# Reordering the last three layers of a four-layer kernel: keys before the query, one norm per tile, phase products in order of use, the gate's root on GpSimd

## What was changed

Linear layer: the key and value products come before the query product, the first down products come earlier, and the context of tile 0 is added before the later gated products. State space layer: the norm is taken for each tile by itself, tile 0's at the end of the linear layer's VectorE program; two gate/up pairs of the feed-forward go ahead of the transposes. Phase layer: ScalarE scales xn.0; VectorE quantizes before it takes the sums of the first tile's positions; the copy of the quantized rows goes ahead of Tanh and Sin; the second gate/up pair goes behind the gate's column; VectorE takes the phase products directly after the running sums; the gate's root is a new GpSimd function. PSUM banks are assigned anew. The ORDER table changes to match and is left out here.

```diff
         def linear_tensor(pe):
...
-            pe.matmul(bank[2][:], w("l1_WqT"), xn[1], start=True, stop=True).then_inc(pe_done, step(ap, "q.1"))
             for h in range(2):
...
+            pe.wait_ge(act_done, done(aa, "high.1"))
+            pe.wait_ge(dve_done, done(ad, "low.1"))
+            pe.matmul(bank[1][:], w("l1_WqT"), xn[1], start=True, stop=True).then_inc(pe_done, step(ap, "q.1"))
             up(2, 0)
+            pe.wait_ge(dve_done, done(ad, "kvb.0"))
+            for c in range(2):
+                ffn_down(pe, ap, ad, 1, 0, c, bank[3], c == 0, False)
             up(0, 1)
...
+            pe.wait_ge(dve_done, done(ad, "q2.1"))
             context(0)
             up(1, 1)
-            pe.wait_ge(dve_done, done(ad, "fh0.1"))
+            ffn_down(pe, ap, ad, 1, 1, 0, bank[0], True, False)
             up(2, 1)
             pe.wait_ge(dve_done, done(ad, "fh1.1"))
             context(1)
-            for c in range(3):
-                ffn_down(pe, ap, ad, 1, 1, c, bank[5], c == 0, c == 2)
+            for c in (1, 2):
+                ffn_down(pe, ap, ad, 1, 1, c, bank[0], False, c == 2)
...
         def linear_vector(dve):
...
             gated(0, 1)
             update(0)
+            context(0)
             gated(1, 1)
-            context(0)
             gated(2, 1)
+            state_norm(dve, ad, 0)
             update(1)
             context(1)
+
+        def state_norm(dve, V, t):
...
+            dve.wait_ge(dve_done, done(ad, f"x.{t}"))
+            statistics_of(dve, V, p + "bn", t)
+            for _ in spread_steps(dve, V, p, slice(4 * t, 4 * t + 4), mean_t(t), None):
+                pass
+            b, q = RT[:, 7, 0:4], RT[:, 6, 0:8]
+            count(dve.tensor_tensor(b, RT[:, 4, 0:4], RT[:, 5, 0:4], ALU.add), p + "b")
...
+            for _ in root_steps(dve, V, p, q, RY[:, 8 * t:8 * t + 8], 8):
+                pass
...
         def space_tensor(pe):
...
+            turned(0)
+            pe.wait_ge(dve_done, done(bd, "low.0"))
+            up(0, 0)
+            up(1, 0)
             for t in range(2):
                 pe.wait_ge(dve_done, done(bd, f"h.{t}"))
-                transposes(pe, bp, f"th.{t}", lambda i: blk(XHT[t], i), bank[t])
+                transposes(pe, bp, f"th.{t}", lambda i: blk(XHT[t], i), bank[TH[t]])
             states(0)
             project(0)
...
         def space_vector(dve):
...
-            for t in range(2):
-                dve.wait_ge(dve_done, done(ad, f"x.{t}"))
-                for i in range(4):
-                    m = dve.bn_stats(STAT[:, 4 * t + i, :], blk(X, 4 * t + i))
-            count(m, "nbn")
...
+            low_half(0)
             normalise(dve, bd, "h.0", 0, XHT[0], mean_t(0), r2_t(0))
-            count(dve.scalar_tensor_tensor(nb, mean, -1.0, RY[:, 0:8], ALU.mult, ALU.mult), "nb")
+            state_norm(dve, bd, 1)
             normalise(dve, bd, "h.1", 1, XHT[1], mean_t(1), r2_t(1))
+            gated(0, 0)
             taps(0)
             taps(1)
             scan(0)
-            low_half(0)
+            gated(1, 0)
             low_half(1)
             scan(1)
-            gated(0, 0)
-            gated(1, 0)
...
         def phase_tensor(pe):
...
+            pe.wait_ge(dve_done, done(cd, "as"))
+            pe.wait_ge(pool_done, done(cl, "x_out"))
+            transposes(pe, cp, "trq", lambda i: blk(xq3, i), bank[3])
             pe.wait_ge(act_done, done(ca, "bh"))
...
             pe.wait_ge(act_done, done(ca, "xqt"))
             gate_up(0)
-            pe.wait_ge(act_done, done(ca, "vgs.1"))
-            gate_up(1)
+            pe.wait_ge(act_done, done(ca, "bwt"))
             pe.wait_ge(dve_done, done(cd, "gcum"))
             for i in range(4):
                 m = pe.matmul(bank[7][:, 8 + i:9 + i], blk(GC, i), w("ident", 0, 1), start=True, stop=True)
             m.then_inc(pe_done, step(cp, "gcol"))
+            gate_up(1)
...
         def phase_scalar(act):
...
+            act.wait_ge(pe_done, done(cp, "trq"))
+            count(act.activation(xqT3[:], bank[3][:], ACT.Copy), "xqt")
             act.wait_ge(pe_done, done(cp, "bz"))
             count(act.activation(w0c, bank[7][:, 0:4], ACT.Tanh, scale=0.5, bias=smalls[:, 20:21]), "bwt")
...
-            act.wait_ge(pe_done, done(cp, "trq"))
-            count(act.activation(xqT3[:], bank[3][:], ACT.Copy), "xqt")
+            act.wait_ge(pe_done, done(cp, "gcol"))
+            count(act.activation(gq, bank[7][:, 8:12], ACT.Copy), "gcol")
...
         def phase_vector(dve):
...
-            dve.wait_ge(pe_done, done(cp, "gcol"))
-            count(dve.tensor_scalar(RT[:, 6, 0:4], bank[7][:, 8:12], 1.0, 128.0, ALU.max, ALU.mult), "gq")
-            for _ in root_steps(dve, cd, "g", RT[:, 6, 0:4], gy3, 4):
-                pass
-            dve.wait_ge(dve_done, done(cd, "gy2"))
-            count(dve.tensor_tensor(w1c, w1c, gy3, ALU.mult), "w1g")
...
             running(WC, wc1, start_of["wc"], "WC")
             running(WS, ws1, start_of["ws"], "WS")
+            dve.wait_ge(act_done, done(ca, "bwt"))
+            count(dve.tensor_scalar(w1c, w0c, -0.5, 0.5, ALU.mult, ALU.add), "w1")
+            count(dve.tensor_scalar(w0c, w0c, 0.5, 0.5, ALU.mult, ALU.add), "w0")
             gated(0)
+            gated(1)
             product(ts3, WS[:], KS[1][:, inner], ALU.mult, "ts", (dve_done, done(cd, "WS")))
-            gated(1)
...
-                    dve.wait_ge(dve_done, done(cd, "w1g"))
+                    dve.wait_ge(pool_done, done(cl, "w1g"))
...
+        def gate_root(pool):
...
+            pool.wait_ge(act_done, done(ca, "gcol"))
+            next_(pool.tensor_scalar(gq, gq, 1.0, None, ALU.max), "gmax")
+            next_(pool.tensor_scalar(gy3.bitcast(i32), gq.bitcast(i32), -0.5, GATE_START, ALU.mult, ALU.add), "g0")
+            next_(pool.tensor_scalar(gh1, gq, -0.5, None, ALU.mult), "gh1")
+            for i in range(3):
+                next_(pool.tensor_tensor(ga3, gy3, gy3, ALU.mult), f"ga{i}")
+                next_(pool.tensor_tensor(ga3, ga3, gh1, ALU.mult), f"gb{i}")
+                next_(pool.tensor_scalar(ga3, ga3, 1.5, None, ALU.add), f"gc{i}")
+                next_(pool.tensor_tensor(gy3, gy3, ga3, ALU.mult), f"gd{i}")
+            pool.wait_ge(dve_done, done(cd, "w1"))
+            next_(pool.tensor_tensor(w1c, w1c, gy3, ALU.mult), "w1g")
...
         def phase_gpsimd(pool):
...
             product(tc3, WC[:], KC[1][:, inner], ALU.mult, "tc", (dve_done, done(cd, "WC")), (act_done, done(ca, "kc.1")))
+            gate_root(pool)
```

More of the change, by code:

```diff
@@ L1053, in build @@
         fh = {layer: ([S[11], S[12], S[15]], S[16:19]) for layer in (1, 2)}
-        pairs = {1: ((4, 5), (6, 7)), 2: ((0, 1), (2, 3))}
+        pairs = {1: ((4, 5), (6, 7)), 2: ((1, 2), (6, 7))}
         def ffn_up(pe, P, V, layer, c, t):
@@ L1113, in linear_tensor @@
             pe.wait_ge(act_done, done(aa, "xn.1"))
-            pe.matmul(bank[2][:], w("l1_WqT"), xn[1], start=True, stop=True).then_inc(pe_done, step(ap, "q.1"))
             for h in range(2):
-                if h:
-                    pe.wait_ge(act_done, done(aa, "high.1"))
-                    pe.wait_ge(dve_done, done(ad, "low.1"))
                 for i in (2 * h, 2 * h + 1):
-                    m = pe.matmul(bank[(3, 1)[h]][:, 256 * (i % 2):256 * (i % 2) + 256], blk(xn[1], i), WKV, start=True, stop=True)
+                    m = pe.matmul(bank[3 - h][:, 256 * (i % 2):256 * (i % 2) + 256], blk(xn[1], i), WKV, start=True, stop=True)
                 m.then_inc(pe_done, step(ap, f"kv.{h}"))
+            pe.wait_ge(act_done, done(aa, "high.1"))
+            pe.wait_ge(dve_done, done(ad, "low.1"))
+            pe.matmul(bank[1][:], w("l1_WqT"), xn[1], start=True, stop=True).then_inc(pe_done, step(ap, "q.1"))
             up(2, 0)
+            pe.wait_ge(dve_done, done(ad, "kvb.0"))
+            for c in range(2):
+                ffn_down(pe, ap, ad, 1, 0, c, bank[3], c == 0, False)
             up(0, 1)
@@ L1242, in linear_vector, with count @@
             update(0)
+            context(0)
             gated(1, 1)
-            context(0)
             gated(2, 1)
+            state_norm(dve, ad, 0)
             update(1)
             context(1)
+        def state_norm(dve, V, t):
+            def count(inst, name):
+                inst.then_inc(dve_done, step(V, name))
+            p = f"s{t}"
+            dve.wait_ge(dve_done, done(ad, f"x.{t}"))
[4 more added lines that the diff above has]
+            count(dve.tensor_tensor(b, RT[:, 4, 0:4], RT[:, 5, 0:4], ALU.add), p + "b")
+            dve.wait_ge(dve_done, done(V, p + "b"))
+            count(dve.tensor_scalar(q[:, 0:4], b, 128.0 * EPS, None, ALU.add), p + "q1")
+            count(dve.tensor_scalar(q[:, 4:8], b, 1.0 + EPS, 128.0 * EPS * EPS, ALU.mult, ALU.add), p + "q")
+            for _ in root_steps(dve, V, p, q, RY[:, 8 * t:8 * t + 8], 8):
+                pass
+            dve.wait_ge(dve_done, done(V, p + "y2"))
```

(69 more changed lines are left out.)

85 lines of the change are left out of this document (36 added, 49 removed), and 42 rows, old and new, of the table ORDER.

## What the kernel has to compute

```python
def _L1_attn_ref(x, Wq, bq, Wk, bk, Wv, bv, Wo, bo):       # linear attention
    Q = jax.nn.elu(x @ Wq.T + bq) + 1.0
    K = jax.nn.elu(x @ Wk.T + bk) + 1.0
    V = x @ Wv.T + bv
    KV = jnp.einsum('bnd,bne->bde', K, V)
    Z = jnp.einsum('bnd,bd->bn', Q, K.sum(axis=1) + 1e-06)
    context = jnp.einsum('bnd,bde->bne', Q, KV) / Z[..., None]
    return context @ Wo.T + bo
...
def _L2_attn_ref(...):                                     # state space layer
    h = (x - mu) * jax.lax.rsqrt(var + eps) * ln_g + ln_b
    mixed = conv3(h)                                       # three taps along the sequence
    u = jnp.tanh(mixed @ Wi + bi)
    x_state = jnp.tanh(mixed @ Wsin + bsin)
    decay = jax.nn.sigmoid(mixed @ Wd + bd)
    select = jax.nn.sigmoid(mixed @ Wsel + bsel)
    states = scan(decay, (1 - decay) * x_state)
    y = select * states @ Wso + bso
    g = jax.nn.sigmoid(mixed @ Wg + bg)
    return x + (g * y + (1.0 - g) * u) @ Wout + bout
...
def _L3_attn_ref(...):                                     # phase layer
    pos_ret = (pos_cos * cumsum(pos_cos * pv) + pos_sin * cumsum(pos_sin * pv)) / sqrtD
    key_ph = jnp.tanh(x @ Wk + bk) * jnp.pi
    value_gates = jax.nn.sigmoid(gelu(concat(x, shift(x)) @ Wg1 + bg1) @ Wg2 + bg2)
    kv_mem_cos = jnp.cumsum(kc_s * kv_values * value_gates, axis=1)
    kv_mem_sin = jnp.cumsum(ks_s * kv_values * value_gates, axis=1)
    gate_cumsum = jnp.maximum(jnp.cumsum(value_gates, axis=1), 1.0)
    kv_ret = (key_cos * kv_mem_cos + key_sin * kv_mem_sin) / (jnp.sqrt(gate_cumsum) * sqrtD)
    blended = bw[..., 0:1] * pos_ret + bw[..., 1:2] * kv_ret
    return x + layernorm(blended) @ Wo + bo
```

## The kernel as it stood

| what | before |
|---|---|
| median of 3 runs, us | 316.08 |
| the profiled execution, its own time, us | 315.16 |
| its span in the trace (slowest core, core 7), us | 313.4 |
| spans of the eight cores, us | 309.4 to 313.4 |
| PE, DVE, ACT, POOL busy, us | 243.5, 215.7, 114.3, 76.0 |
| chain that ended last | PE 57%, DVE 31%, ACT 5%, issue 3%, DMA 2% |
| one 128x512 tile normalised on VectorE (L431, four blocks), us | 1.12 |

### Its profile

The page is one execution under the profiler, slowest core; times in us unless marked ns, Lnnn a source line. Parts: engine busy times, 40 slices in busy tenths (PEclk is TensorE's granted clock), DMA queues, the critical chain, the costliest instruction groups (busy, mean ns, idle before and its releaser), DMA issues.

```text
span 313.4 us, 3626 instructions; the slowest of 8 cores (309.4 to 313.4 us)
## 1 busy us (share of the span) xinstructions
PE 243.5 (78%) x1270; PEld 187.5 (60%) x1270; DVE 215.7 (69%) x581; ACT 114.3 (36%) x202; POOL 76.0 (24%) x68
## 2 busy tenths in 40 slices
PE   0997736699959999999997994893499979582625
PEld 0865524477637888988886892683247753361424
DVE  1599999957863366555765368557777399549696
ACT  0333632235413322432322245642675125942111
POOL 0019997300696000000000000001330000463260
PEclk9999985969969999999999998899579999967769
DMA  7995000000000300000000000000000000000000
GB/s 154 380 346 198 0 0 0 0 2 1 1 0 2 120 33 0 0 2 0 3 0 0 2 0 0 0 4 0 1 0 0 2 0 1 0 2 0 0 0 33
DMA packets 1890, 10.09 MB, mean 32 GB/s; under 512 B 336, under 2 KB 720, under 8 KB 1360
## 3 DMA queue, kind: packets, MB, share of 16 engines
q1 hardware_dynamic: 1872, 9.86, 9.7%
HBM read 9.59 MB, written 0.26 MB: 31 GB/s over the span
## 4 chain that ended last, share of the span: by engine, by line
PE 57%; DVE 31%; ACT 5%; issue 3%; DMA 2%; SPq 0%; DVEq 0%
PE bank L722 9%; PE bank L711 4%; PE bank L709 4%; PE bank L710 4%; PE bank L1073 3%; PE bank L423 3%; PE bank L506 3%; PE bank L443 2%; DVE SR L649 2%; DVE TOK L602 2%; DMA W<-pack_dram 2%; DVE SR L647 2%; PE bank L512 2%; PE bank L1523 2%; PE bank L1524 1%
## 5 line engine op out<-in xcount | busy, mean ns | idle before, releaser
L937 DVE TENSOR_TENSOR SR<-SR,bank 128x512 f32<-128x512 f32 x32 | 22.0, 687 | 34.9 <-ACT SR L851 32.2
L851 ACT ACTIVATE SR<-bank 128x512 f32<-128x512 f32 x32 | 19.1, 597 | 57.5 <-PE bank L711 52.4
L722 PEld LDWEIGHTS bank<-W,SR 128*128 128x128 f32 x256 | 32.7, 191 | 3.1 <-issue 1.2
L722 PE MATMUL bank<-W,SR 128*128 128x128 f32 x256 | 33.4, 275 | 0.0
L1471 POOL MEMSET W<- 1x512 f32 x2 | 1.0, 516 | 117.1 <-DVE TOK L1215 117.0
L709 PE MATMUL bank<-xl,w12h 128*128 128x512 f32 x64 | 27.9, 435 | 0.0
L711 PE MATMUL bank<-xh,w12h 128*128 128x512 f32 x64 | 25.4, 397 | 0.0
L506 PE MATMUL bank<-SR,W 128*128 128x512 f32 x16 | 11.5, 811 | 17.6 <-DVE SR L658 17.6
L710 PE MATMUL bank<-xh,w12l 128*128 128x512 f32 x64 | 25.0, 390 | 0.0
L864 DVE SCALAR_TENSOR_TENSOR TOK<-bank,ROUTE,TOK 128x128 f32<-128x128 f32 x64 | 18.0, 344 | 3.5 <-PE bank L722 3.4
L443 PEld LDWEIGHTS bank<-W,SR 128*128 128x128 f32 x96 | 13.4, 157 | 10.4 <-issue 9.1
(11 more groups left out here) (395 smaller groups left out, 613.6 us busy)
## 6 DMA issues: line engine op xcount, KB each, us to landing
W<-pack_dram SPq DMA_DIRECT2D x1, 3072.0 KB, 24.7
W<-pack_dram SPq DMA_DIRECT2D x1, 1546.5 KB, 16.4
TOK<-ints_dram SPq DMA_DIRECT2D x1, 1152.0 KB, 6.3
TOK<-tok_dram SPq DMA_DIRECT2D x2, 512.0 KB, 7.6
TOK<-tok_dram SPq DMA_DIRECT2D x1, 1024.0 KB, 10.8
W<-pack_dram SPq DMA_DIRECT2D x1, 581.5 KB, 8.0
SIN<-phase_dram SPq DMA_DIRECT2D x1, 512.0 KB, 10.8
ROWS<-rows_dram SPq DMA_DIRECT2D x1, 323.0 KB, 12.5
```

The lines of the kernel that those rows point to most:

```text
L722: p = pe.matmul(blk(bank[6 + m % 2], i), blk(gt[k % 3], i), w("w3", 256 * (m % E) + 128 * c, 256 * (m % E) + 128 * c + 128), start=(c == 0 ...
L851: act.activation(sil[c], bank[2 + 2 * c][:], ACT.Silu).then_inc(act_done, step(ma, f"sil.{k}"))
L937: dve.tensor_tensor(gt[k % 3], sil[c], bank[3 + 2 * c][:], ALU.mult).then_inc(dve_done, step(md, f"gated.{k}"))
```

## Timing with the edit

Change in run time: -1.0%.

| | before | after |
|---|---|---|
| median, us | 316.36 | 313.15 |
| lowest to highest of 4 runs, us | 315.89 to 316.95 | 312.68 to 313.62 |
| profiled execution: span of the slowest core, us | 313.4 | 311.3 |
| DVE busy, POOL busy, us | 215.7, 76.0 | 222.1, 81.6 |

The ratio of after to before is 0.990, 95% interval 0.987 to 0.993: 3.1 us less (1% of 316.4). Every ratio in this document compares only executions in the faster of the chip's two states, so it is not exactly the quotient of the medians. The forecast was 8.1 us less, with 312.0 us as its upper bound: the kernel became faster, as forecast, but by 3.1 us where 8.1 were expected.

The account below looks back on a forecast made before the run. The last three layers were taken as bound by a chain alternating between TensorE and VectorE. Gains of 2.2 and 6.3 us sum to 8.5, from 316.1 to 307.6 us; predicted 308.0 for possible new waits, range 304.3 to 312.0.

Parts of the forecast that it names:

- the phase layer's mechanism: Phase layer: quantized rows copied before Sin, products needing only running sums, start about 7 us earlier; third gate/up pair 6.3 us.
- only 0.7 us would be given back: Phase layer: loss of 0.7 us expected from GpSimd's products running beside VectorE's.
- The root was to finish just as the blend: Phase layer: the root's 16 GpSimd steps, 0.51 us for a small one, take 8.2 us and end when the blend needs them.
- the last update of the linear layer: End of linear layer: last down product about 2 us earlier, so the update stays nearly at its old time despite tile 0's norm.
- mixing in the state space layer starts when it did: State space layer: tile 1's statistics wait for TensorE's turn and the low half, yet mixing starts at its old time.
- 2.2 us for the products done in the gap: State space layer: two gate/up pairs (eight products of about 0.24 us) and four transposes run in TensorE's gap, gaining 2.2 us.
- the bad case: Root steps stretched to 1 us, blend waits 8 us, tile 0's norm delays the update 1.5 us: 317.3 us; chance slower 0.04.
- The sum of the forecast: Whole kernel: 2.2 us from the state space layer plus 6.3 us from the phase layer, 8.5 us less.

## Review

### Why the prediction was wrong

The main cause of the small gain: VectorE's steps were stretched by GpSimd work that the new order puts beside them. With the overlap removed in three places (position products cut to one column, the residual additions of both layers moved in GpSimd's order) the ratio to the kernel before was 0.979 (0.973 to 0.984), where the change as it is has 0.990 (0.987 to 0.993). That kernel leaves out most of the position products, so it shows the cause and is not a kernel to use. It was forecast that 8.5 us would go, and about 3.1 us went. The engines' own work was forecast rightly in most places; what was priced too low was what they do to each other. In what follows, times of stretches are medians of the eight cores unless said otherwise.

- **Held: the phase layer's mechanism.** The products of the phase layer were to start about 7 us earlier, since VectorE no longer waits 3.86 us for the gate's column nor computes the root for 1.85 us. From the layer's statistics to the first product it took 26.3 us instead of 31.9, so 5.6 us. It took 24.7 us, the full 7, on the two cores on which TensorE's granted clock stayed at 1.00 in this stretch; on the other six it was 0.72. The forecast took no account of the clock.
- **Failed, and the main term: that only 0.7 us would be given back because GpSimd's products now run beside VectorE's.** They gave back 3.0 us: the stretch of the four products and the small step behind them went from 2.82 to 5.80 us on every core, and to 2.79 us with GpSimd's products cut to one column. In the kernel before, GpSimd ran the last two of these products while VectorE stood waiting. Had ScalarE or TensorE held this stretch, cutting GpSimd's products would have left it as it was.
- **Missed: the work that the root pushes ahead of itself.** The root was to finish just as the blend, the VectorE step that uses it, wants it. Its 16 steps on GpSimd took 5.6 us (286.34 to 291.94) and not 8.2, and were done 5 us ahead of the blend at 296.85. But GpSimd's additions to the residual, behind the root in its order, fell beside the first quantization of the hidden rows, which went from 3.75 to 5.12 us. With the additions put ahead of the position products it took 3.75 us on all cores; that gain was then lost to a lower clock at the end of the kernel.
- **Nearly held: the last update of the linear layer was expected at nearly its old time.** On the slowest core of either kernel the last down product came forward by 1.4 us and not 2 (23.75 us behind the end of the experts' combination, against 25.17). Tile 0's norm then held the update by 2.0 us (products done at 213.37, update at 215.42). Between cores of like clock the layer's last addition came 0.2 to 0.5 us later. The medians differ by 1.4 us, but the kernel with the old linear layer and only the phase layer changed shows 1.1 us of that too, so most of it is the clock and not the change.
- **Failed: that mixing in the state space layer starts when it did.** Counted from the linear layer's last addition, the first state product came 1.6 us later, 11.54 us against 9.98. With GpSimd's residual additions held back it was 9.99 us. It was again the overlap: two steps of 0.16 us took 0.64 and 1.07 us.
- **Held, but eaten: 2.2 us for the products done in the gap.** From the first state product to the phase statistics it took 22.1 us instead of 24.6, so 2.4 us. The later update and the later mixing took it back: from the experts to the phase statistics the changed kernel took 62.3 us against 61.8, or 61.3 and 61.5 us on the two cores whose clock in the linear layer was as on most cores of before. With the phase layer's part of the change alone, on top of the old linear and state space layers, the ratio was 0.992 (0.989 to 0.995), the same as the whole change within the intervals. With the state space layer's additions held back, the same stretch took 59.8 us, 2.0 us less than before.
- **Not forecast, in favour:** from the scans of the phase products to the first quantization 0.9 us less. The last two gate/up pairs ran at a granted clock of 0.75 to 0.94 instead of 0.52 to 0.56 and took 2.8 to 3.5 us instead of 4.7 to 5.0. They start 1.0 us later behind the scans than before: a VectorE step on four columns that now stands ahead of them took 1.00 us beside GpSimd, and TensorE finished its position products at the same moment.

That the kernel without the three overlaps comes near the forecast is in part luck. Against the kernel before it lost 1.4 us to the clock in its last stretch and got only 5.5 of the 7 us ahead of the phase products, but it gave back nothing there and had the 0.9 us that nobody forecast. The forecast of the bad case, 317.3 us, does not follow from its own terms either, which give 317.1 (307.6, 8 us of wait and 1.5 us of norm).

What stays open: how much of the remaining difference is the clock. The sum of the forecast would want another 1.8 us beyond the 6.7 us of the run without overlaps; its last stretch took 1.4 us longer than before at a lower clock, which would cover most of it, but no run removed that. What sets the clock in the linear layer, ahead of the phase products and in the last stretch is open too.

### What to carry to other kernels

Before work is moved earlier into an engine's wait, look at what the other of VectorE and GpSimd does at the new time, not at the old one: price each VectorE step with two SBUF inputs, and each small tensor-scalar step, at its own length and what is left of the GpSimd instruction beside it. When something is put ahead in GpSimd's order, follow everything behind it to where it now lands. Move a norm in front of an update only if it ends before the update's operands are there; here it ended 2.0 us behind them. And compare a stretch between kernels only at like granted clock: here the same linear layer took 27.2 us on some cores and 28.5 on others.

### What the runs showed of the hardware

- A VectorE step on two to four columns is not small beside GpSimd: 0.16 us became 1.07 us, 0.23 us became 1.11 us. Large steps grew by much the same amount (0.69 to 1.76 us). The small ones ended when the GpSimd instruction beside them did (223.37 and 223.34 us, 282.98 and 282.95), the large one at 280.16, 0.54 us after GpSimd's at 279.62. GpSimd was delayed as well: its product of 1.26 us took 1.71.
- GpSimd's steps on 128x4 took 0.20 to 0.24 us each and came 0.28 to 0.32 us apart where VectorE left it alone, cheaper than the 0.51 us of a one-column step in the kernel before, which the forecast used. Two of them took 0.72 us beside VectorE's products.
- With the phase layer's additions early, the granted clock was 0.50 from 300 to 306 us on the slowest core, the lower of TensorE's two levels (1.2 GHz), behind an idle time of 8.24 us. The kernel before had nearly the same idle time there (8.18 us) and the same low clock behind it (0.51 from 303 to 307 us), but the full clock again from 307 us on. Its last six transposes took 0.88 us, those with the additions early 1.54. The length of the idle time alone does not tell the two apart. The price was 1.4 to 1.6 us: 14.4 to 14.7 us for the last stretch against 13.05.
- A gain that every core shows need not show in the time. With the additions early, 1.4 us were gained on all eight cores and 1.4 to 1.6 us lost on all eight to a lower clock further on. With tile 0 scaled on VectorE, seven cores took 24.9 us ahead of the phase products where the changed kernel took 26.3, and two of them, the slowest core among them, lost 1.6 us in the last stretch.
